# Building placement products from a tensor in PSUM, and moving attribute scatters from two projections into an attention layer

## What was changed

Constants: 28 blocks of attention (`NS`) take three late columns each, 84 in all. The placing phase scatters the other 331 columns and the short last one. The projections scatter nothing.

`is_lane`, the first operand of the long product that builds `lanes`, moves from two buffers in SBUF to one in PSUM. The counting row it is compared with (`ps_ids`) is kept in PSUM too, and so is the input of `same_chunk`. To make room, small PSUM tensors share banks.

In the attention of layer 1, ScalarE copies three positions and three columns of attributes for each block, and GpSimd scatters them after the sixteen gathers of the block.

```diff
-LATE = (36, 68)
-EN = EB - sum(LATE)
+LB = 3
+LATE = LB * NS
+EN = EF - LATE
...
-        is_lane = sb("place_is_lane", [P, 2, C4, P], F32)
...
+        is_lane = tmp.enter_context(nc.psum_tensor("ps_place_is_lane", [P, C4, P], F32))
+        ps_ids = tmp.enter_context(nc.psum_tensor("ps_ids", [P, 512], F32))
...
                 def lanes_of(g):
-                    u, c = g % 2, C4 * g
-                    if g >= 2:
-                        dve.wait_ge(s_lanes, g - 1)
-                    nc.vector.tensor_tensor(is_lane[:, u, :, :], k.lane[:, :].unsqueeze(1).to_broadcast([P, C4, P]),
+                    c = C4 * g
+                    if g:
+                        dve.wait_ge(s_lanes, g)
+                    nc.vector.tensor_tensor(is_lane[:, :, :], ps_ids[:, 0:P].unsqueeze(1).to_broadcast([P, C4, P]),
                                             k.pos_lane[:, c:c + C4].unsqueeze(2).to_broadcast([P, C4, P]),
                                             ALU.is_equal).then_inc(s_is, 1)
...
-                    nc.vector.tensor_tensor(lanes[:, u, :, :, :], is_lane[:, u, :, :].unsqueeze(1).to_broadcast([P, V, C4, P]),
+                    nc.vector.tensor_tensor(lanes[:, u, :, :, :], is_lane[:, :, :].unsqueeze(1).to_broadcast([P, V, C4, P]),
                                             k.values[:, :, c:c + C4].unsqueeze(3).to_broadcast([P, V, C4, P]),
                                             ALU.mult).then_inc(s_lanes, 1)
...
-                    nc.vector.tensor_scalar(places[:, 1, C4 - 1, :], k.chunk_ids[:, :], k.pos_chunk[:, c:c + 1], None,
+                    nc.vector.tensor_scalar(places[:, 1, C4 - 1, :], ps_ids[:, 0:NC], k.pos_chunk[:, c:c + 1], None,
                                             ALU.is_equal).then_inc(s_same, 1)
...
# attend_phase, GpSimd, after the gathers of a block
+                        if late and c % SG == SG - 1:
+                            v = c // SG
+                            pool.wait_ge(s_late, 2 * i + v + 1)
+                            pool.sem_inc(s_late_go, 1)
+                            for j in range(LB):
+                                pool.indirect_dma_start(k.rec_b, bass.IndirectOffsetOnAxis(late_at[:, v, j:j + 1], 0),
+                                                        late_rows[:, v, j, :], None).then_inc(s_late_done[v], 16)
...
# attend_phase, ScalarE, in name_rows
+                    if late:
+                        if block.n >= 2:
+                            act.wait_ge(s_late_done[block.v], 16 * LB * block.a)
+                        nc.scalar.copy(late_at[:, block.v, :], k.late_pos[:, at(block.s * LB, LB)])
+                        nc.scalar.copy(late_rows[:, block.v, :, :], k.late_attr[:, at(block.s * LB, LB), :]).then_inc(s_late, 1)
...
-                project_phase(nc, k, "p0", KC, D, k.w0, copy_rows, add_relu, setup=keep_degree,
-                              late=(EN, EN + LATE[0]))
+                project_phase(nc, k, "p0", KC, D, k.w0, copy_rows, add_relu, setup=keep_degree)
...
-                              store=lambda t, slot: [(rows_of(value_key_table, t), slot[:, 0:2 * D])],
-                              late=(EN + LATE[0], EB))
+                              store=lambda t, slot: [(rows_of(value_key_table, t), slot[:, 0:2 * D])])
...
+                attend_phase(nc, k, "l1", value_key_table, query, sums1, C ** -0.5, keep_largest=False, rooms=rooms,
+                             late=True)
```

More of the change, by code:

```diff
@@ L252, in _ @@
                 attr = k.edge_attr[0:P * EF, :].rearrange("(p c) a -> p c a", p=P)
-                act.dma_start(k.attr[:, :, :], attr[:, 0:EN, :]).then_inc(s_attr, 16)
-                act.dma_start(k.late_attr[:, 0:EF - EN, :], attr[:, EN:EF, :]).then_inc(s_attr, 16)
-                act.dma_start(k.late_attr[0:REST, EF - EN, :], k.edge_attr[P * EF:E, :]).then_inc(s_attr, 16)
+                act.dma_start(k.attr[:, 0:EN, :], attr[:, 0:EN, :]).then_inc(s_attr, 16)
+                act.dma_start(k.late_attr[:, :, :], attr[:, EN:EF, :]).then_inc(s_attr, 16)
+                act.dma_start(k.attr[0:REST, EN, :], k.edge_attr[P * EF:E, :]).then_inc(s_attr, 16)
                 act.wait_ge(s_values, 64)
@@ L323, in _ @@
                 step(nc.vector.tensor_scalar(k.pos_i[:, :], ps_pos[:, :], -1.0, None, ALU.add))
-                step(nc.vector.tensor_copy(k.late_pos[:, :], k.pos_i[:, EN:EB]))
+                step(nc.vector.tensor_copy(k.late_pos[:, :], k.pos_i[:, EN:EF]))
                 step(nc.vector.tensor_single_scalar(tile_i[:, :], k.pos_i[:, :], 7, ALU.arith_shift_right))
@@ L361, in load_weights, with scatter_columns @@
     sp.wait_ge(s_rows, 16 * len(rows))
[L364 to L369, removed]
+def scatter_columns(pool, k, first, last, s_done):
+    for n in range(first, last):
+        rows, c = (REST, EF) if n == EN else (P, n)
+        j, turn = n % len(s_done), n // len(s_done)
         if turn:
             pool.wait_ge(s_done[j], 16 * turn)
-        pool.indirect_dma_start(k.rec_b, bass.IndirectOffsetOnAxis(pos[0:rows, c - offset:c - offset + 1], 0),
-                                attr[0:rows, c - offset, :], None).then_inc(s_done[j], 16)
+        pool.indirect_dma_start(k.rec_b, bass.IndirectOffsetOnAxis(k.pos_i[0:rows, c:c + 1], 0),
+                                k.attr[0:rows, n, :], None).then_inc(s_done[j], 16)
 def all_scattered(pool, n, s_done):
@@ L435, in place_phase @@
         ps_w = tmp.enter_context(nc.psum_tensor("ps_w", [P, KC, KC, P], F32))
-        ps_total = tmp.enter_context(nc.psum_tensor("ps_dst_total", [P, TR], F32))
-        ps_tiles = tmp.enter_context(nc.psum_tensor("ps_tiles", [1, 512], F32))
-        ps_turn = tmp.enter_context(nc.psum_tensor("ps_order_turn", [P, 2, CQ, P], F32))
+        ps_turn_2 = tmp.enter_context(nc.psum_tensor("ps_order_turn", [P, CQ, P], F32))
+        ps_small = tmp.enter_context(nc.psum_tensor("ps_small", [P, 512], F32))
+        is_lane = tmp.enter_context(nc.psum_tensor("ps_place_is_lane", [P, C4, P], F32))
+        ps_ids = tmp.enter_context(nc.psum_tensor("ps_ids", [P, 512], F32))
+        ps_total, ps_tiles = ps_small[:, NC:NC + TR], ps_small[0:1, 0:NC]
+        ps_turn = (ps_w[:, :, :, :].rearrange("p i o q -> p (i o) q"), ps_turn_2[:, :, :])
         s_is, s_lanes, s_far, s_near, s_same, s_placed = (
@@ L498, in _ @@
             def _(pool):
-                scatter_columns(pool, k, 0, START_COLUMN, k.pos_i, k.attr, 0, s_done)
+                scatter_columns(pool, k, 0, START_COLUMN, s_done)
                 pool.wait_ge(s_start, 1)
@@ L506, in _ @@
                                             bass.IndirectOffsetOnAxis(start[:, q:q + 1], 0)).then_inc(s_src, 16)
-                scatter_columns(pool, k, START_COLUMN, EN, k.pos_i, k.attr, 0, s_done, begun=START_COLUMN)
-                all_scattered(pool, EN, s_done)
+                scatter_columns(pool, k, START_COLUMN, EN + 1, s_done)
+                all_scattered(pool, EN + 1, s_done)
             @block.scalar
@@ L573, in _ @@
                 pe.wait_ge(s_counts, TR // DT)
-                nc.tensor.matmul(ps_total[:, :], k.ones[0:EP, :], counts[:, :], start=True, stop=True).then_inc(s_totals, 1)
+                nc.tensor.matmul(ps_total, k.ones[0:EP, :], counts[:, :], start=True, stop=True).then_inc(s_totals, 1)
                 for n in range(2):
@@ L586, in _ @@
                     for q in range(CQ):
-                        ins = nc.tensor.transpose(ps_turn[:, n, q, 0:CR], rows_f[:, q, :], k.ident[0:CR, 0:CR])
+                        ins = nc.tensor.transpose(ps_turn[n][:, q, 0:CR], rows_f[:, q, :], k.ident[0:CR, 0:CR])
                     ins.then_inc(s_turned, 1)
@@ L673, in starts @@
                     dve.wait_ge(s_totals, 1)
-                    totals_to_chunks(nc, step, ps_total[:, :], chunks_f[:, :], ends_a[:, :], total_i[:, :], k.zeros_t[:, :])
-                    step(nc.vector.scalar_tensor_tensor(spare_places[:, :], chunks_f[:, :], float(P), ps_total[:, :],
+                    totals_to_chunks(nc, step, ps_total, chunks_f[:, :], ends_a[:, :], total_i[:, :], k.zeros_t[:, :])
+                    step(nc.vector.scalar_tensor_tensor(spare_places[:, :], chunks_f[:, :], float(P), ps_total,
                                                         ALU.mult, ALU.subtract))
@@ L693, in keep_tiles @@
                     dve.wait_ge(s_tiles, n + 1)
-                    nc.vector.tensor_copy(tiles[:, 0:NC], ps_tiles[:, 0:NC]).then_inc(s_tiles_kept, 1)
+                    nc.vector.tensor_copy(tiles[:, 0:NC], ps_tiles).then_inc(s_tiles_kept, 1)
                 def lanes_by_dst():
@@ L715, in keep_order @@
                     dve.wait_ge(s_turned, 2)
-                    step(nc.vector.tensor_copy(k.lane_a[:, 0:NC].rearrange("p (q c) -> p q c", q=CQ), ps_turn[:, 0, :, 0:CR]))
-                    step(nc.vector.tensor_copy(k.src_at[:, 0:NC].rearrange("p (q c) -> p q c", q=CQ), ps_turn[:, 1, :, 0:CR]))
```

(27 more changed lines are left out.)

## The program it belongs to

```python
h = relu(layernorm(x)); x = x + layer0(h, src, dst, edge_weight)        # weighted sum by src, then W
h = relu(layernorm(x)); x = x + layer1(h, edges)                        # 8-head attention, softmax by dst
h = relu(layernorm(x)); x = x + layer2(h, edges)                        # GAT with self loops, layernorm
h = relu(layernorm(x))
# layer 3
msg_input = concatenate([h[src], h[dst], edge_attr_16])
hidden    = relu(msg_input @ mW1 + mb1)
messages  = hidden @ mW2 + mb2
aggregated = segment_sum(messages, src, N)
x = x + h + (relu(concatenate([h, aggregated]) @ uW1 + ub1) @ uW2 + ub2)
```

## Baseline

| | before |
|---|---|
| median of 3 runs | 4147.97 us |
| the profiled execution, its own time | 4144.75 us |
| span of the profile | 4142.7 us |
| VectorE busy | 2977.0 us |
| TensorE busy | 2971.9 us |
| GpSimd busy | 2320.8 us |
| ScalarE busy | 2092.9 us |

### Profiler output for the unedited kernel

One profiled execution on the slowest core, in us unless ns is written; L12 is line 12 of the kernel. 1 busy time (PEld: TensorE's weight loads), 2 busy tenths in 40 slices (PEclk: granted clock), 3 DMA queues, 4 the chain that ended last, 5 costly groups with the idle time before them and its releaser, 6 DMA issues. The chain is left out here.

```text
span 4142.7 us, 62541 instructions
## 1 busy us (share of the span) xinstructions
PE 2971.9 (72%) x11557; PEld 1935.1 (47%) x11603; DVE 2977.0 (72%) x6088; ACT 2092.9 (51%) x4688; POOL 2320.8 (56%) x2219
## 2 busy tenths in 40 slices
PE   4887804556567477877754677776089999999798
PEld 3776703334344355656533444444044444444456
DVE  8977804555554599999867777777768888888445
ACT  3797802333331355566502666664117777777321
POOL 3888876777766566666502777774005555555100
PEclk9998956777778799999987777777599999999899
DMA  3002002333331666666612444444135666666500
GB/s 134 5 8 45 19 7 88 103 103 104 103 60 64 183 192 196 199 187 198 164 42 82 121 121 124 122 121 72 42 120 168 176 176 176 176 176 176 143 0 31
DMA packets 286136, 468.36 MB, mean 113 GB/s; under 512 B 103065, under 2 KB 191487, under 8 KB 285929
## 3 DMA queue, kind: packets, MB, share of 16 engines
q0 software_dynamic: 127360, 355.00, 30.7%
q1 hardware_dynamic: 153605, 101.78, 9.1%
q10 hardware_dynamic: 5102, 10.84, 0.7%
HBM read 425.87 MB, written 41.87 MB: 113 GB/s over the span
## 5 line engine op out<-in xcount | busy, mean ns | idle before, releaser
L2061 POOL DMA_INDIRECT x_nodes<-dst_table,m_idx x440 | 416.6, 947 | 586.4 <-ACT m_idx L2069 286.3
L1307 POOL DMA_INDIRECT l_gathered<-xl_table,l_idx x448 | 468.9, 1047 | 337.7 <-ACT l_idx L1319 192.0
L1781 PE MATMUL l_ps_sums<-l_values,l_is_lane 128*128 128x257 f32 x880 | 328.4, 538 | 359.9 <-ACT l_values L1757 359.8
L1307 POOL DMA_INDIRECT l_gathered<-value_key_table,l_idx x448 | 449.9, 1004 | 240.5 <-issue 130.5
L372 POOL DMA_INDIRECT rec_b<-attr_rows,pos_i x312 | 453.7, 1454 | 158.1 <-issue 158.1
L1174 POOL DMA_INDIRECT l_gathered<-h_table,l_idx x440 | 417.3, 948 | 151.4 <-issue 114.0
L2163 PE MATMUL m_ps_sums<-x_nodes 128*128 128x512 f32 x880 | 467.2, 613 | 8.6 <-ACT x_nodes L2092 3.2
L1781 PEld LDWEIGHTS l_ps_sums<-l_values,l_is_lane 128*128 128x128 f32 x880 | 224.4, 267 | 463.8 <-issue 335.7
L552 PE MATMUL ps_place<-place_chunks,place_lanes 128*128 128x440 f32 x1664 | 366.1, 377 | 89.4 <-DVE place_lanes L609 45.2
L1443 PE MATMUL l_ps_sums<-l_values,l_is_lane 128*128 128x272 f32 x896 | 353.4, 534 | 103.9 <-DVE sums L1578 50.4
L2150 PE MATMUL m_ps_hidden<-src_parts,m_lane_is 128*128 x880 | 418.3, 557 | 4.9 <-issue 3.6
(11 more groups left out here) (334 smaller groups left out, 6064.8 us busy)
## 6 DMA issues: line engine op xcount, KB each, us to landing
l_lane_row<-lane_rows_a SPq DMA_DIRECT2D x224, 128.0 KB, 3.3
m_lane_row<-lane_rows SPq DMA_DIRECT2D x88, 160.0 KB, 4.0
l_gathered<-value_key_table,l_idx POOLq DMA_INDIRECT x448, 4.0
l_gathered<-xl_table,l_idx POOLq DMA_INDIRECT x448, 2.8
l_gathered<-h_table,l_idx POOLq DMA_INDIRECT x440, 2.7
x_nodes<-dst_table,m_idx POOLq DMA_INDIRECT x440, 3.8
value_key_table<-p_slots SPq DMA_DIRECT2D x26, 256.0 KB, 2.0
x_nodes<-x_table SPq DMA_DIRECT2D x2, 3328.0 KB, 12.4
```

What stands on the lines that cost most here:

```text
L1307: pool.indirect_dma_start(gathered[:, c, j, :], None, table, bass.IndirectOffsetOnAxis(idx[:, c, j:j + 1], 0))\
L1781: nc.tensor.matmul(ps_sums[:, G * u + j, 0:width], is_lane[:, u, j, :], values[:, u, j, :], start=True, stop=True).then_inc(s_sums, 1)
L2061: pool.indirect_dma_start(gathered[:, c, :], None, table, bass.IndirectOffsetOnAxis(idx[:, u, j:j + 1], 0))\
```

## Expected

The prediction took the placing phase as bound by GpSimd at its end and the attention, after the change, by GpSimd: 4148 - 100 (placing) - 18 (projections) + 30 (attention) = 4060 us, between 4030 and 4105 us.

## Measured

The edit saved 2.7% of the run time.

The changed kernel takes 4037.02 us (median of 4 runs, 4031.65 to 4040.87) against 4147.09 us before (4 runs). The ratio is 0.9731, with a 95% interval of 0.9714 to 0.9748. The profiled execution has a span of 4035.9 us, 106.8 us less than the 4142.7 us of before.

A forecast was written before the change was run, and what follows sets the result against it.

The forecast's parts named there:

- what ends the placing phase and when: Placing phase: scatters end near 500 us, earlier than the products, which then set the end, near 528 instead of 629 us.
- what a projection waits for: Two projections: each loses a GpSimd tail of some 9 us, -18 us together.
- the price of a scatter in the attention: Attention of layer 1: 84 added scatters at 1.27 us each add 107 us to GpSimd's 580, giving 687 us.
- VectorE's long product of two SBUF inputs keeps GpSimd from issuing scatters: Placing phase: a scatter starting inside the product takes 2.85 us; with an input in PSUM, about 1.27 us an issue throughout.
- -100 us forecast: Placing phase: with an input in PSUM it ends near 528 instead of 629 us.
- VectorE would pay 8 us: Placing phase: 8 us allowed for the PSUM read in `same_chunk` and the single `is_lane` buffer.
- the products, not the scatters, would end the phase near 528 us: Placing phase: 332 scatters and 8 gathers take about 430 us, ending before the products, which set the end near 528 us.
- The scatters were forecast to end near 500 us: Placing phase: 332 scatters and 8 gathers at about 1.27 us an issue take about 430 us.
- -18 us forecast: Two projections: each loses a GpSimd tail of some 9 us.
- +30 us forecast: Attention: GpSimd's 687 us stretches the 672 us phase by 15 us; imperfect meshing and 56 more ScalarE copies make +30.
- The allowance of 15 us for two engines that do not mesh: Attention: part of +30 us beyond GpSimd's 15 us stretch, for imperfect meshing with VectorE (busy 609 of 672 us) and ScalarE copies.

## Review

### Why the prediction was right, and where it missed

The prediction named 4060 us with 4030 to 4105 us; the kernel takes 4037.02 us. The time lies in the range. The direction and the mechanism were right. Three steps were not: what ends the placing phase and when, what a projection waits for, and the price of a scatter in the attention. The misses, -21, -9 and +11 us, partly cancel, so the total is closer than its parts.

**The main cause.** The prediction said that VectorE's long product of two SBUF inputs keeps GpSimd from issuing scatters (its indirect DMAs of edge attributes). That is what happens, and it is more than the whole net gain. With only the lane matrix put back into SBUF, and all else of the change kept, the kernel takes 4169.85 us instead of 4037.02: each of the 104 products of 2.29 us holds one issue, for 1.30 us on average, 135.6 us in all. With the input in PSUM the 332 scatters take 972 ns each instead of 1454, so the 109 us in which GpSimd worked on alone, after the other engines had ended their part of the placing phase, are gone. In the Trainium skill, the page SBUF — State Buffer, section Who interferes with whom, says that a VectorE instruction with two SBUF inputs contends with a GpSimd instruction that reads SBUF; the measured 1.30 us a product agree. The same section of the Trainium skill infers that such a product does not stall the generation of descriptors; for these indirect scatters the measurement says otherwise, and it decides.

**Placing: -100 us forecast, -121 us measured.** In this phase matrix products carry the edge values to their places while GpSimd scatters. The step that failed is that VectorE would pay 8 us and the products, not the scatters, would end the phase near 528 us. VectorE did pay, and more (the comparison with a scalar takes 672 instead of 465 ns, 52 times 0.2 = 11 us; in all it is busy for 398 instead of 378 us), but its work in the phase ended at 505.7 us, 16 us earlier than before. Two of its waits took that up. Its waits for TensorE fell from 46.7 to 28.3 us, which is room for most of the 20 us of added work. And before it had waited 21.6 us for the rows gathered by destination, which GpSimd issues behind its 130th scatter. Waits in the placing phase before, as the engine that waited and what ended it:

```profile
DVE w_raw L698 <- DMA dst_rows<-by_dst_dst,start_of_row: 21.6, 1, 21.6
```

These gathers were issued at 313.9 us before and at 233.7 us after, and the wait has gone from the list. With the long product's input back in SBUF they were issued at 303.5 us, and 7.7 us of the wait came back. So a faster GpSimd also let VectorE end earlier, through a wait that the forecast did not count. The scatters were forecast to end near 500 us and ended at 505.4 us, as late as VectorE, but the next phase begins only 10.9 us behind the last issue, against 1.8 us behind VectorE's last work where that ends the phase. So the scatters still end it, by some 9 us. With every scatter left where it was, 20 fewer in this phase, layer 0 began 10.8 us earlier.

**The projections: -18 us forecast, -27 us measured.** The mechanism was right, the term too small. It counted the time up to the last issue. A phase also waits until its last scatters have landed and its block has ended, and the next work began 4.8 us and 7.3 us behind the last issue of the two. VectorE's gap behind the first projection, before and after:

```profile
1261.73 4.34 DVE L926 BATCH_NORM_STATS2 n_stats<-x_nodes 128x6 f32<-128x256 f32 x13 [13.32 <-PEq L1043]
```

```profile
1126.93 4.34 DVE L930 BATCH_NORM_STATS2 n_stats<-x_nodes 128x6 f32<-128x256 f32 x13 [0.32 <-PEq L1046]
```

The time from VectorE's last work in the second projection to the next transfer fell from 16.5 to 2.6 us. The two differences, 13.0 and 13.9 us, are the 27 us.

**The attention: +30 us forecast, +41 us measured.** GpSimd was expected to be full, at 450 us busy, 130 us of gaps and 107 us of added scatters, 687 us, and it is: 550 us busy plus 161 us in the 0.30 us gaps between issues is 711 of the 715 us from its first issue to its last. The term was too small because a scatter moved into the attention was priced at 1.27 us with its gap. It takes (550.3 - 449.0) / 84 = 1.21 us without one, since here the attention's own products read two tensors from SBUF. Of the 84 scatters 25 took over 1.1 us, and 24 of these ended some 0.83 us behind the end of such a product. VectorE and GpSimd in the attention after the change (the row of VectorE holds two products of 1.22 us; the first ends at 1613.79 us):

```profile
1612.57 2.35 DVE L1598 TENSOR_TENSOR x_nodes<-l_gathered,x_nodes 128x1024 f32<-128x1024 f32 x2
```

```profile
1612.80 1.82 POOL L1317 DMA_INDIRECT rec_b<-l_late_rows,l_late_at  x1 [0.30 <-issue]
```

The issue ends at 1614.62 us, 0.83 us behind the first product. In all the scatters take 84 x (1.21 + 0.30) = 127 us instead of 107, and the gathers' own gaps, with hardly a wait left between them, came to 139 instead of 130 us. The allowance of 15 us for two engines that do not mesh had no working behind it; that it covered part of this is luck. VectorE then waits 74 instead of 46 us for gathered rows. With the 84 scatters left out the attention takes 708.6 us instead of 748.5 and the kernel 3995.38 us.

**What the sum of the two halves shows.** The change is a large gain and a small loss. With the placing products changed and every scatter left where it was, the kernel takes 4013.09 us, 24 us less than the whole change. With the scatters moved and the products as before it takes 4181.9 us, 35 us more than before. Moving the scatters wins 26 us in the projections and loses 43 us in the attention, and layer 0 begins 11 us later. The forecast took two terms of the move from the profile with the right signs, -18 and +30, and so already had the move as a loss; the third, the 20 scatters more at the end of the placing phase, it put at nothing, since it had the products end that phase.

### What to carry to other kernels

Before moving GpSimd's DMA issues out of a phase that they lengthen, look at what makes an issue long: if the long issues all end at one distance behind the end of a VectorE instruction (here 0.83 us), that instruction's operands are the thing to change. For a product or comparison of two tensors one of the two inputs in PSUM is enough, the output does not matter, and it is the long products that count. Work for GpSimd is free only in a phase where its busy time plus the gaps between issues leave room; here GpSimd's waits in the attention, beyond the ordinary 0.30 us gaps, came to 84 us, and it was given 127 us of work.

### What the hardware showed beside that

- A VectorE instruction with one tensor input can hold an issue too. The scaling of 3612 elements within SBUF took 2.22 us, 0.61 ns an element, where a reduction of 3584 took 3.88 us, 1.08 ns an element. The issue that started inside it took 2.35 us and ended 0.81 us behind it. The same page and section of the Trainium skill name the mode of VectorE that uses both ports for one tensor as the other case that contends; this pair agrees with it. The comparison of 440 elements fits as well. From SBUF to SBUF it takes 461 ns and holds issues; with its input in PSUM it takes 672 ns and holds none. The difference is 0.48 ns an element, about what separates the scaling from the reduction, so in PSUM it seems to lose the faster mode (argued from these times, not tested). Timelines of VectorE and of GpSimd after:

```profile
386.24 2.22 DVE L728 TENSOR_SCALAR new_node<-new_node 128x3612 f32<-128x3612 f32 x1
```

```profile
386.92 2.35 POOL L373 DMA_INDIRECT rec_b<-attr_rows,pos_i  x1 [0.30 <-issue]
```

- Which instructions hold an issue can be counted over the eight traces, from the issues that started well inside one, at least 0.17 us before its end; a held one is longer than usual and ends 0.80 to 0.87 us behind it. Held were 602 of 606 in the attention's product of two SBUF tensors and 50 of 51 in the comparison of 440 elements from SBUF. Not one of 87 was held in that comparison from PSUM, not one of 845 in the long product with an input in PSUM, not one of 659 in a reduction of 1024 elements within SBUF, and only one of 127 in a scan of 128 elements whose two inputs are in SBUF. So two SBUF inputs are no rule for every operation.
- The held issue does not slow the long product: it takes 2.287 us on average beside held issues and 2.286 us without them. The scaling did vary: 2.03 us in five of the eight kernels and 2.22 us in the three where an issue that began 0.6 us before it ran to its usual length. That these 0.2 us are the other side of the same contention was not tested.
- Reading and writing PSUM costs the comparison of 512 elements with two inputs nearly nothing (697 against 683 ns), but reading PSUM costs the comparison of 440 elements with a scalar 0.2 us (672 against 465 ns).
